# Third layer of a four-layer kernel: output projection folded into the value weights, and 4-bit rounding by clamped integer writes

### What does this kernel compute?

```python
# attention half: D_MODEL = 256, D_INNER = 512, EPS = 1e-6
def _phi(x):
    return jax.nn.elu(x) + 1.0
# Wq, Wk, Wv: (256, 512), Wo: (512, 256), with biases bq, bk, bv, bo

# feed-forward half: H, I = 256, 704
_GRID = jnp.array([0.0, 0.5, 1.0, 1.5, 2.0, 3.0, 4.0, 6.0])
_MID = jnp.array([0.25, 0.75, 1.25, 1.75, 2.5, 3.5, 5.0])

def fp4_quant_dequant(x):
    xb = x.reshape(shape[:-1] + (shape[-1] // 16, 16))
    scale = jnp.max(jnp.abs(xb), axis=-1, keepdims=True) / 6.0
    scale = jnp.maximum(scale, jnp.float32(1e-12))
    xn = xb / scale
    idx = jnp.searchsorted(_MID, jnp.abs(xn))
    q = _GRID[idx] * jnp.sign(xn) * scale
    return q.reshape(shape)
```

### What was edited?

The output projection is moved in front of the attention: Wv·Wo (256 by 256) and bv·Wo are computed once, at the start of the layer, from transposed value weights. The values are then 256 wide instead of 512, with a 257th column of ones, so that one product per group of rows gives the projected numerator (untransposed) and the denominator. The projection products and the copies of the numerator are gone, and VectorE adds the bias straight out of PSUM. In the rounding, the scaled magnitude is clamped and written as a 16-bit integer, where the write rounds; compares with six of the seven midpoints are gone, and one multiplication of the reciprocal scales by `BELOW` is new. The order of the first weight loads, and of some steps on each engine, changes with it.

```diff
-        self.cnt, self.sgn = (a.sb(f"{tag}_{m}", [P, n], BF16) for m in ("cnt", "sgn"))
+        self.cnt, self.sgn = a.sb(f"{tag}_cnt", [P, n], I16), a.sb(f"{tag}_sgn", [P, n], BF16)
...
+        st.link(V.tensor_scalar(amax, amax, BELOW, None, ALU.mult))
...
     def count_high(self, dve, st, mag, lo):
-        st.link(V.tensor_scalar(cnt, mag, 5.0, 2.0, ALU.is_gt, ALU.mult))
-        for mid in (2.5, 3.5):
-            st.link(V.scalar_tensor_tensor(cnt, mag, mid, cnt, ALU.is_gt, ALU.add))
-        st.link(V.tensor_scalar(cnt, cnt, 2.0, None, ALU.mult))
+        V.tensor_scalar(high, mag, 5.0, 2.0, ALU.is_gt, ALU.mult)
+        st.link(V.tensor_scalar(cnt, mag, 2.0, 4.0, ALU.max, ALU.min))
+        st.link(V.tensor_tensor(high, high, cnt, ALU.add))
+        st.link(V.tensor_scalar(high, high, 2.0, -4.0, ALU.mult, ALU.add))
...
     def count_low(self, dve, st, mag, lo):
-        for mid in (0.25, 0.75, 1.25, 1.75):
-            st.link(V.scalar_tensor_tensor(cnt, mag, mid, cnt, ALU.is_gt, ALU.add))
+        st.link(V.tensor_scalar(cnt, mag, 2.0, 2.0, ALU.min, ALU.mult))
+        st.link(V.tensor_tensor(cnt, cnt, high, ALU.add))
...
+            def value_weights():
+                pe.wait_ge(o_loaded, 16)
+                for c in range(CT):
+                    flow.wait_emptied(pe, ("wt", c))
+                    product(("vo", c), C, [(wv_t[:, f, c * P:(c + 1) * P], wo[:, f, :]) for f in range(DT_)])
+                flow.wait_emptied(pe, "bt")
+                product("bo", C, [(bv_t[:, f, :], wo[:, f, :]) for f in range(DT_)])
+                for c in range(CT):
+                    flow.wait_emptied(pe, ("vo", c))
...
             def value(t):
-                for j in range(TJ):
-                    product(("v", t, j), DI, [(xn_t[:, c, j * P:(j + 1) * P], wv[:, c, :]) for c in range(CT)])
+                for half in range(2):
+                    bank = flow.open(pe, "bank", ("v", t, half))
+                    for i in range(2):
+                        j = 2 * half + i
+                        for c in range(CT):
+                            ins = nc.tensor.matmul(bank[:, i * C:(i + 1) * C], xn_t[:, c, j * P:(j + 1) * P], wvo[:, c, :],
+                                                   start=c == 0, stop=c == CT - 1)
+                    flow.fill(ins, ("v", t, half))
...
             def numerator(t):
...
-                for f in range(DT_):
-                    bank = flow.open(pe, "bank", ("nm", t, f))
-                    for j in range(TJ):
-                        ins = nc.tensor.matmul(bank[:, j * P:T], v[:, j, f * P:(f + 1) * P], scores(j),
-                                               start=j == 0, stop=j == TJ - 1)
-                    flow.fill(ins, ("nm", t, f))
-                bank = flow.open(pe, "bank", ("den", t))
                 for n in range(TJ):
-                    for j in range(n + 1):
-                        ins = nc.tensor.matmul(bank[:, n:n + 1], scores(j)[:, (n - j) * P:(n - j + 1) * P], ones, start=j == 0, stop=j == n)
-                flow.fill(ins, ("den", t))
-
-            def attention_out(t):
-                for f in range(DT_):
-                    flow.wait_emptied(pe, ("nm", t, f))
-                for j in range(TJ):
-                    product(("o", t, j), C, [(num_t[:, f, j * P:(j + 1) * P], wo[:, f, :]) for f in range(DT_)])
+                    product(("nm", t, n), C + 1, [(scores(j)[:, (n - j) * P:(n - j + 1) * P], v[:, t % 2, j, :]) for j in range(n + 1)])
```

More of the change, by code:

```diff
@@ L15 @@
 BF16 = mybir.dt.bfloat16
+I16 = mybir.dt.int16
 ALU = mybir.AluOpType
@@ L1532 @@
 FP4 = 16
+BELOW = 1.0 - 2.0 ** -22
 DEN_EPS = 1e-6
@@ L1537, with __init__ @@
 class Fp4:
-    def __init__(self, a, nc, tag, n):
-        self.nc, self.calls = nc, 0
-        self.cnt, self.sgn = (a.sb(f"{tag}_{m}", [P, n], BF16) for m in ("cnt", "sgn"))
+    def __init__(self, a, nc, tag, n, high):
+        self.nc, self.high = nc, high
+        self.cnt, self.sgn = a.sb(f"{tag}_cnt", [P, n], I16), a.sb(f"{tag}_sgn", [P, n], BF16)
         self.amax, self.scale, self.half = (a.sb(f"{tag}_{m}", [P, n // FP4]) for m in ("amax", "scale", "half_scale"))
@@ L1560, in views @@
         m = slice(lo // FP4, (lo + n) // FP4)
-        return self.cnt[:, lo:lo + n], self.sgn[:, lo:lo + n], self.amax[:, m], self.scale[:, m], self.half[:, m]
+        return (self.cnt[:, lo:lo + n], self.high[:, lo:lo + n], self.sgn[:, lo:lo + n], self.amax[:, m], self.scale[:, m],
+                self.half[:, m])
     def scaled(self, dve, st, k, mag, lo):
         V = self.nc.vector
-        cnt, sgn, amax, scale, half = self.views(mag, lo)
+        cnt, high, sgn, amax, scale, half = self.views(mag, lo)
         blocks = mag.rearrange("p (m i) -> p m i", i=FP4)
@@ L1575, in count_high @@
         V = self.nc.vector
-        cnt = self.views(mag, lo)[0]
-        st.link(V.tensor_scalar(cnt, mag, 5.0, 2.0, ALU.is_gt, ALU.mult))
-        for mid in (2.5, 3.5):
-            st.link(V.scalar_tensor_tensor(cnt, mag, mid, cnt, ALU.is_gt, ALU.add))
-        st.link(V.tensor_scalar(cnt, cnt, 2.0, None, ALU.mult))
+        cnt, high = self.views(mag, lo)[0:2]
+        V.tensor_scalar(high, mag, 5.0, 2.0, ALU.is_gt, ALU.mult)
+        st.link(V.tensor_scalar(cnt, mag, 2.0, 4.0, ALU.max, ALU.min))
+        st.link(V.tensor_tensor(high, high, cnt, ALU.add))
+        st.link(V.tensor_scalar(high, high, 2.0, -4.0, ALU.mult, ALU.add))
     def count_low(self, dve, st, mag, lo):
         V = self.nc.vector
-        cnt = self.views(mag, lo)[0]
-        for mid in (0.25, 0.75, 1.25, 1.75):
-            st.link(V.scalar_tensor_tensor(cnt, mag, mid, cnt, ALU.is_gt, ALU.add))
+        cnt, high = self.views(mag, lo)[0:2]
+        st.link(V.tensor_scalar(cnt, mag, 2.0, 2.0, ALU.min, ALU.mult))
+        st.link(V.tensor_tensor(cnt, cnt, high, ALU.add))
     def restored(self, dve, st, mag, lo, out):
         V = self.nc.vector
-        cnt, sgn, amax, scale, half = self.views(mag, lo)
+        cnt, high, sgn, amax, scale, half = self.views(mag, lo)
         st.link(V.tensor_tensor(cnt, cnt, sgn, ALU.mult))
@@ L1607, in layer2 @@
         xq, xq_t = a.sb("xq", [P, TJ * C]), a.sb("xq_t", [P, CT, T])
-        q_t, k_t, v = a.sb("q_t", [P, DT_, T]), a.sb("k_t", [P, DT_, T]), a.sb("v", [P, TJ, DI])
+        q_t, k_t, v = a.sb("q_t", [P, DT_, T]), a.sb("k_t", [P, DT_, T]), a.sb("v", [P, 2, TJ, C + 1])
         e_up = a.sb("e_up", [P, 2, DT_, T])
         e_q, e_k, up = e_up[:, 0], e_up[:, 1], e_up[:, :, :, :].rearrange("p a f n -> p (a f n)")[:, 0:TJ * I_]
-        score_t, num_t = a.sb("score_t", [P, sum(T - j * P for j in range(TJ))]), a.sb("num_t", [P, DT_, T])
+        score_t = a.sb("score_t", [P, sum(T - j * P for j in range(TJ))])
+        wvo, bvo = a.sb("wvo", [P, CT, C]), a.sb("bvo", [P, C])
         den, rden = a.sb("den", [P, TJ]), a.sb("rden", [P, TJ])
@@ L1614, in layer2 @@
         hidden, hq_t = a.sb("hidden", [P, 2, TJ * I_]), a.sb("hq_t", [P, 2, IT, P])
+        flat = hq_t[:, :, :, :].rearrange("p a k q -> p (a k q)")
+        wv_t = flat[:, 0:DT_ * C].rearrange("p (f c) -> p f c", c=C)
+        bv_t = flat[:, DT_ * C:DT_ * (C + P)].rearrange("p (f q) -> p f q", q=P)
         raw = hidden[:, :, :].rearrange("p a n -> p (a n)")[:, 0:6 * I_PAD]
-        fx, fh = Fp4(a, nc, "fx", TJ * C), Fp4(a, nc, "fh", 4 * I_PAD)
+        high = a.sb("high", [P, 4 * I_PAD], I16)
+        fx, fh = Fp4(a, nc, "fx", TJ * C, high), Fp4(a, nc, "fh", 4 * I_PAD, high)
         flow = Flow(a, bank=8)
@@ L1619, in layer2 @@
         fp4_loaded, dve_step = a.sem("fp4_loaded"), a.sem("dve_step")
-        var_ready, std_ready, xn_ready, phi_ready, v_ready, h_ready, x_done, again_ready = (
-            a.sem(n) for n in ("var_ready", "std_ready", "xn_ready", "phi_ready", "v_ready", "h_ready", "x_done", "again_ready"))
+        var_ready, std_ready, xn_ready, phi_ready, h_ready, x_done, again_ready = (
+            a.sem(n) for n in ("var_ready", "std_ready", "xn_ready", "phi_ready", "h_ready", "x_done", "again_ready"))
         WEIGHTS, LAST = 3, B - 1
@@ L1666, in _ @@
             sp.dma_start(w[:, BQ.start:], w_dram[:, BQ.start:]).then_inc(bias_loaded, 16)
+            sp.dma_start(w[:, WV], w_dram[:, WV]).then_inc(v_loaded, 16)
             sp.dma_start(w[:, WK], w_dram[:, WK]).then_inc(k_loaded, 16)
-            sp.dma_start(w[:, WV], w_dram[:, WV]).then_inc(v_loaded, 16)
             sp.dma_start(w[:, WO], w_dram[:, WO]).then_inc(o_loaded, 16)
@@ L1687, in normal_in, with queries @@
                     flow.fill(ins, ("xt", t, c))
-            def query_key(t):
+            def queries(t):
                 for c in range(CT):
                     flow.wait_emptied(pe, ("xt", t, c))
-                for name, wx, loaded in (("q", wq, q_loaded), ("k", wk, k_loaded)):
-                    if not t:
-                        pe.wait_ge(loaded, 16)
-                    for f in range(DT_):
```

(128 more changed lines are left out.)

### Where does the old version spend its time?

How to read it: one execution, slowest core, us unless ns; L and a number is a source line. 1 busy time by engine, 2 the same in 40 slices (tenths; PEclk the granted TensorE clock), 3 DMA queues, 4 the chain that set the end, 5 groups by cost and what they waited for, 6 DMA issues and landing times. The chain is left out here.

```text
span 4517.0 us, 56247 instructions
## 1 busy us (share of the span) xinstructions
PE 4370.8 (97%) x19737; PEld 2560.5 (57%) x19737; DVE 2493.9 (55%) x5791; ACT 1686.0 (37%) x3239; POOL 201.4 (4%) x324
## 2 busy tenths in 40 slices
PE   7999989999999999999999999999999898999999
PEld 3444545666667566666766666566656454333333
DVE  6666653252433425243252523787899798666665
ACT  2444442232222423223232232444443322455555
POOL 0221210000000000000000000000000000000000
PEclk8999999999999999999999999999999899999999
DMA  3011112112121121212111121000000000111110
GB/s 84 16 19 32 18 45 76 61 66 84 56 82 68 71 79 56 75 66 84 73 68 66 56 94 63 9 1 1 1 1 1 20 1 16 21 20 24 26 23 21
DMA packets 51491, 196.47 MB, mean 43 GB/s; under 512 B 9720, under 2 KB 19328, under 8 KB 34184
## 3 DMA queue, kind: packets, MB, share of 16 engines
q1 hardware_dynamic: 50416, 192.84, 13.0%
q10 hardware_dynamic: 816, 0.20, 0.0%
HBM read 169.54 MB, written 4.33 MB: 38 GB/s over the span
## 5 line engine op out<-in xcount | busy, mean ns | idle before, releaser
L1122 PE MATMUL l_exp_out<-l_w,l_hidden 128*128 128x256 f32 x4096 | 905.3, 381 | 0.4
L1112 PE MATMUL l_hid<-l_xn_t,l_w 128*128 128x512 f32 x2048 | 891.1, 593 | 0.0
L1122 PEld LDWEIGHTS l_exp_out<-l_w,l_hidden 128*128 128x128 f32 x4096 | 774.1, 190 | 118.9 <-issue 9.0
L1236 ACT ACTIVATE l_hidden<-l_hid,l_w 128x512 f32<-128x512 f32 x512 | 351.3, 686 | 930.3 <-PE l_hid L1112 930.3
L1112 PEld LDWEIGHTS l_hid<-l_xn_t,l_w 128*128 128x128 f32 x2048 | 388.9, 190 | 466.4 <-issue 453.6
L506 DVE TENSOR_REDUCE l3f_row_max<-l3f_bank 128x1 f32<-128x512 f32 x512 | 327.7, 685 | 176.8 <-PE l3f_bank L386 176.4
L1403 DVE SCALAR_TENSOR_TENSOR l_moe<-l_exp_out,l_gates,l_moe 128x256 f32<-128x256 f32 x256 | 123.7, 483 | 450.4 <-PE l_exp_out L1122 444.8
L462 ACT ACTIVATE l3f_prob_t<-l3f_bank 128x512 f32<-128x512 f32 x512 | 277.2, 596 | 217.9 <-PE l3f_bank L393 217.9
L503 DVE CUSTOM_DVE_ANT_0 l_masked<-l_bank,l_mask 128x256 f32<-128x256 f32 (+3 forms) x512 | 226.8, 487 | 159.5 <-PE l_bank L386 158.5
L393 PE MATMUL l3f_bank<-l3f_qk_t 32*128 32x512 f32 x1024 | 303.0, 637 | 0.9 <-ACT l3f_prob_t L462 0.5
L386 PE MATMUL l3f_bank<-l3f_qk_t 32*128 32x512 f32 x1024 | 297.2, 644 | 6.6 <-DMA l3f_qk_t<-l3f_packed 6.4
(11 more groups left out here) (467 smaller groups left out, 6064.8 us busy)
## 6 DMA issues: line engine op xcount, KB each, us to landing
l_w<-in_w SPq DMA_DIRECT2D x128, 1024.0 KB, 4.9
l_mix<-l_cum SPq DMA_DIRECT2D x32, 512.0 KB, 3.8
l_qk_t<-l_packed SPq DMA_DIRECT2D x128, 64.0 KB
l3f_qk_t<-l3f_packed SPq DMA_DIRECT2D x128, 64.0 KB
all_x<-in_x SPq DMA_DIRECT2D x8, 512.0 KB, 6.4
out_x<-all_x SPq DMA_DIRECT2D x7, 512.0 KB, 3.0
l_hidden<-in_fp4w SPq DMA_DIRECT2D x1, 2304.0 KB
l_qk_t<-l_max_rows SPq DMA_DIRECT2D x128, 2.0 KB
```

What stands on the lines that cost most here:

```text
L1112: ins = nc.tensor.matmul(bank[:, :], w1[:, e % 2, c, f * P:(f + 1) * P], xn_t[:, c, :], start=c == 0, stop=c == CT - 1)
L1122: ins = nc.tensor.matmul(bank[:, 0:C], hidden[:, e % 2, f, j * P:(j + 1) * P], w2[:, e % 2, f, :], start=f == 0, stop=f == HF - 1)
L1236: hid.empty(nc.scalar.activation(hidden[:, e % 2, f, :], bank[:, :], ACT.Relu, bias=w[:, B1][:, e * HF + f:e * HF + f + 1]), (e, f))
```

### How long did it take before?

| what | value |
|---|---|
| median of 3 runs | 4514.52 us (4509.23 to 4521.08) |
| span of the profiled execution | 4517.0 us |
| TensorE matmul busy (PE) | 4370.8 us, 97% of the span |
| TensorE weight load busy (PEld, overlaps PE) | 2560.5 us, 57% |
| VectorE busy (DVE) | 2493.9 us, 55% |
| ScalarE busy (ACT) | 1686.0 us, 37% |
| third layer | about 2816 to 3530 us of the span |

### Did it help?

Run time went down by 2.5%.

The changed kernel took 4404.3 us (median; 4402.1 to 4411.38) against 4517.8 us for the kernel before in the same comparison (4509.23 to 4521.14): a ratio of 0.9751, 95% interval 0.9738 to 0.9765. That is 113 us less, inside the range forecast, 4 us from its slow end, and short of the 140 us that the sum gave.

What follows compares the result with a forecast made beforehand. The prediction took TensorE to pace the third layer, with VectorE needing to get faster too. Savings of 144 - 11 + 8, about 140 us, gave 4376 us, range 4354 to 4408.

Steps and rivals of the forecast that it cites:

- the sum: Third layer: 144 us of products gone, minus 11 us added, plus 8 us of idle time, about 140 us saved.
- TensorE paces the layer: Third layer: TensorE sets the pace, 99.2 of 100 us busy in mid-layer, with VectorE at 80.6.
- 144 us of products go from TensorE, about 11 us are added: Third layer, eight tiles: 155 us of products go, counted at 93%; combined weights, copies and waits cost about 11 us.
- the 133 us forecast: TensorE in the third layer: 144 us of products gone less about 11 us added for combined weights.
- The mis-sized term: Third-layer numerator on TensorE: about 82 us by columns becomes about 36.5 us, so 45 us go.
- the 7% allowed for: TensorE's saved products: pipelined rows overlap, so only 93% of 155 us was counted, 144 us.
- VectorE loses about 150 us by the rounding: Third-layer rounding: cheaper 16-bit passes take some 12 us from each hidden tile, 150 us in all.
- the way to a slower kernel: VectorE rounding: 16-bit integer writes at a rate twice as bad, some 200 us more, about 4590 us; slower 0.03.
- Idle stretches near the end shrink by some 8 us: Third layer's end: TensorE idles about 10 us in 100 with VectorE at 94; lighter VectorE recovers some 8 us.

### Why was the prediction right, and which of its steps missed?

The main cause of the gain: the fold takes about 17 us of products per tile off TensorE, which paces the third layer, and the cheaper rounding keeps VectorE from taking over that pace. Measured, TensorE's busy time in the layer fell from 679.8 to 554.2 us and VectorE's from 593.9 to 436.0 us, and the kernel from 4517.8 to 4404.3 us. Neither half does it alone: the fold with the old rounding took 4503.3 us, the rounding with the old products 4485.2 us, against 4515.2 us beside them. That is 12 and 30 us; together they give 113 us. The layer was to give about 141 us and gave 115.8: 7.4 us are missing in TensorE's busy time, 17.8 us in its idle time, and the measured time ended 4 us inside the range.

- **TensorE paces the layer.** Right. With the new rounding and the old products it was busy 665.9 of 673.7 us, so only less work on TensorE could take more off; with the fold added and banks emptied early, it was busy 545.9 of 567.7 us.
- **144 us of products go from TensorE, about 11 us are added.** A little too large. In the order of time a tile went from 24.64 to 7.80 us in the steps concerned, 134.7 us over eight tiles, and the one-time products of the weights cost 5.3 us. The busy time fell by 125.6 us, against the 133 us forecast. The mis-sized term is the numerator's: its groups' busy times overlap each other and their neighbours by more than the 7% allowed for. A tile's numerator fills 8.79 us, some 70 us in eight, where the forecast scaled one group's busy time to 82 us.
- **VectorE loses about 150 us by the rounding.** Right: 158 us in all, and with the fold in place the old rounding left it 586.3 us and the new one 436.0, which is 150 us. Writes of 16-bit integers took 1.62 us for 2816 elements, not more than the 3.09 us of an old pass, so the way to a slower kernel, integer writes at half the rate of the old passes, was not there.
- **Idle stretches near the end shrink by some 8 us.** This step failed: TensorE's idle time rose by 9.8 us. The waits for rounded hidden tiles did go (18.2 us before, none after), but the forecast did not ask who empties the banks now. ScalarE used to copy values and numerators out of PSUM, and of this path VectorE emptied only the banks of the denominators and of the output, which cost TensorE one wait of 0.8 us. After the change the values' banks wait for VectorE's bias sum and the numerators' banks for its output, at fixed places in its order, often behind a rounding step. In the last tile VectorE's order is that of the kernel before, where it did no harm. TensorE comes round to the same eight banks and waits: 32.0 us in all, among them 9.87 us in the last tile. That these waits were the loss was shown by moving VectorE's emptying steps ahead of rounding steps in seven places and nothing else: 4372.4 us, 32 us less, although other waits grew by 9.5 us. That this time is close to the 4376 us forecast does not speak for the forecast, which was made for the order without the moves.

Part of what such a wait costs is not in it. After the 9.87 us a group of twelve records took 5.45 us instead of 2.95 us, about half speed. In that stretch the granted clock was 0.54 (the last column but two), so mostly at the lower of its two levels (1.2 and 2.4 GHz), and behind it 1.00:

```profile
3381.80:3387.30 5.50, 5.47 (x13) 3.80 (x14) 5.40 (x8) 0.00 (x0) 0.00 (x0) 0.54 0.00 0
```

After a wait of 3.96 us such a group took 4.63 us, at 0.65; after one of 1.57 us eight records took 2.63 us in place of 2.53, at 1.00. TensorE's busy time for the same products was 554.2 us with the waits and 545.9 us with fewer; with the fold and the old rounding it was 572.4 us, at a mean granted clock of 0.90. The Trainium skill, page "TensorE: Matmul & The Clock Gate", section "What's actually happening", has two levels of that clock, 1.2 and 2.4 GHz, set by how busy the array has been. The trace agrees as far as the factor of two goes (5.45 to 2.95 us is 1.85).

What stays open: how much of the remaining 21.8 us of TensorE's idle time another order could take, and how the 39 us that order gave with the old rounding split into single steps. Neither was tried. Open too is why in four of the eight tiles of the kernel before the products right after the denominators ran 1.7 us slower without a wait ahead of them, and in none with the new rounding and the old products.

### What carries over to other kernels?

When a change moves the emptying of a PSUM bank from one engine to another, look where in the new engine's fixed order that step stands, and put it ahead of the long steps: the bank's next user waits for it, whatever the engine's total load. Before products are taken off the pacing engine, compare the work left on it with that of the next engine in the same stretch; here the fold with the old rounding, some 546 us of matmuls beside 586 us on VectorE, gave 12 us, and 56 us with the banks emptied early, where the cheaper rounding made it 113 and 143 us. Size a saving by the order of time of one tile, not by adding up busy times of groups, which overlap.

### What did the runs show of the hardware?

- Products with one column are far from free: the 20 records of a tile's denominators took 2.29 us, half of the 4.51 us of the 20 records with 257 columns that replaced both them and the numerator.
- 16-bit integers cost what 16-bit floats cost on VectorE: the sum of two tiles of 2816 took 1.626 us, the old multiplication of two bfloat16 tiles 1.620 us. A product with a 32-bit result took 3.09 us, from a bfloat16 source before as from an int16 source after.
- A long wait of TensorE is paid for again in the products after it (5.45 us in place of 2.95 after 9.87 us), a short one hardly (2.63 us in place of 2.53 after 1.57 us): from the waits of the fold alone to those of banks emptied early with the new rounding, busy time for the same products went from 572.4 to 545.9 us.
- TensorE also ran slower without having stood still: in four of eight tiles the products after 20 records of one column took about 8.8 us in place of 7.1 us, at a granted clock of 0.80 in one of them.
